# Loading the weights of additional chunks in four pieces, two under way at a time

**Profile.** How to read it: one execution, slowest core, us unless ns; L and a number is a source line. 1 busy time by engine, 2 the same in 40 slices (tenths; PEclk the granted TensorE clock), 3 DMA queues, 4 the chain that set the end, 5 groups by cost and what they waited for, 6 DMA issues and landing times.

```text
span 117.1 us, 3425 instructions
## 1 busy us (share of the span) xinstructions
PE 101.6 (87%) x1337; PEld 84.1 (72%) x1337; DVE 62.2 (53%) x192; ACT 39.2 (33%) x89; POOL 27.0 (23%) x52
## 2 busy tenths in 40 slices
PE   6998995899999999898996929999999979999600
PEld 2475873678689999477996815898998969988400
DVE  0010788897996979788643500462472741744420
ACT  0031447659963434390544420033042130130000
POOL 6000197300040273200201000041140240130531
PEclk9999999999999999999999995999999999999995
DMA  3999499999999999999975960379999810010000
GB/s 65 343 331 391 143 272 456 437 431 442 420 420 425 420 316 249 386 414 437 431 319 128 420 241 7 73 297 386 376 421 359 356 48 0 6 37 6 6 33 29
DMA packets 6245, 31.53 MB, mean 269 GB/s; under 512 B 1598, under 2 KB 2897, under 8 KB 4690
## 3 DMA queue, kind: packets, MB, share of 16 engines
q1 hardware_dynamic: 4082, 28.62, 63.8%
q10 hardware_dynamic: 1856, 2.13, 5.1%
q0 software_dynamic: 288, 0.53, 1.2%
HBM read 30.74 MB, written 0.79 MB: 269 GB/s over the span
## 4 chain that ended last, share of the span: by engine, by line
issue 32%; PE 28%; DVE 10%; POOL 9%; DMA 7%; ACT 5%; ACTq 3%; POOLq 3%; DVEq 0%
PE bank L758 10%; DMA slots<-uv_wT_d 7%; PE bank L953 7%; POOL out L545 4%; POOL rstd L492 4%; PE bank L833 3%; DVE uT L1038 3%; ACTq L587 2%; PE bank L916 2%; POOLq L571 1%; ACT expl L675 1%; PE bank L856 1%; ACT L675 1%; ACT w_room L602 1%; PE bank L924 1%
## 5 line engine op out<-in xcount | busy, mean ns | idle before, releaser
L986 PE MATMUL bank<-slots,v 128*64 128x256 f32 x176 | 24.2, 404 | 2.3 <-issue 2.3
L953 PE MATMUL bank<-xc,slots 128*64 128x64 f32 x704 | 22.6, 223 | 0.9 <-issue 0.9
L953 PEld LDWEIGHTS bank<-xc,slots 128*64 128x64 f32 x704 | 22.0, 138 | 1.3 <-issue 1.0
L986 PEld LDWEIGHTS bank<-slots,v 128*64 128x64 f32 x176 | 16.5, 146 | 6.8 <-issue 4.1
L699 ACT ACTIVATE v<-v 128x256 f32<-128x256 f32 x24 | 9.2, 417 | 31.4 <-DVE v L1287 31.4
L492 POOL TENSOR_TENSOR rstd<-vare,minus_half 128x1 f32<-128x1 f32 x14 | 8.0, 568 | 41.4 <-DVE vare L1033 41.4
L758 PE MATMUL bank<-w_room 128*128 128x512 f32 x54 | 13.6, 399 | 1.3 <-POOL w_room L510 1.0
L758 PEld LDWEIGHTS bank<-w_room 128*128 128x128 f32 x54 | 9.8, 188 | 4.1 <-issue 2.1
L1311 DVE SCALAR_TENSOR_TENSOR rotary<-bank,wt,rotary 128x256 f32<-128x256 f32 x6 | 2.9, 484 | 18.4 <-PE bank L986 18.4
L726 PE MATMUL bank<-slots 128*128 128x256 f32 x48 | 12.0, 396 | 0.6 <-DMA slots<-patchesT_d 0.4
L726 PEld LDWEIGHTS bank<-slots 128*128 128x128 f32 x48 | 9.0, 197 | 3.7 <-DMA slots<-patchesT_d 1.3
(11 more groups left out here) (136 smaller groups left out, 141.9 us busy)
## 6 DMA issues: line engine op xcount, KB each, us to landing
slots<-expert_w_d SPq DMA_DIRECT2D x11, 2048.0 KB, 18.1
ninth<-expert_w_d SPq DMA_DIRECT2D x1, 2048.0 KB, 9.0
slots<-patchesT_d SPq DMA_DIRECT2D x6, 256.0 KB, 6.1
slots<-embed_wT_d ACTq DMA_DIRECT2D x6, 128.0 KB, 4.7
slots<-uv_wT_d ACTq DMA_DIRECT2D x1, 640.0 KB, 8.4
slots<-uv_wT_d SPq DMA_DIRECT2D x1, 512.0 KB, 4.3
slots<-o_wT_d SPq DMA_DIRECT2D x1, 512.0 KB, 4.9
rotary<-expert_b_d SPq DMA_DIRECT2D x2, 256.0 KB, 13.9
```

Of the source, the lines that this page charges most:

```text
L953: mm = pe.matmul(hid_bank(n, c // 4)[at:at + P // 2, c % 4 * CHUNK:(c % 4 + 1) * CHUNK], w1(n)[:, k, c * P + at:c * P + at + P // 2], xc[: ...
L986: mm = pe.matmul(yc_bank(p)[side(n), :], hid[:, p % 2, c, side(n)], w2(2 * p + n)[:, c, :], start=(c == 0), stop=(c == DK - 1))
```

**Timings so far.**

| what | value |
|---|---|
| time, median of 3 runs (lowest to highest) | 118.01 us (117.96 to 118.26) |
| the profiled execution: its time, its span | 118.88 us, 117.1 us |
| TensorE matmul busy | 101.6 us (87%) |
| issues of the four additional weight loads | 62.19, 74.91, 77.27, 82.66 us |
| issue to landing of these, us | 8.7 to 12.3 |
| first matmul with the weights of additional chunks 0, 1 | 89.88, 91.92 us |
| `hidden` of additional chunks 2 and 3 together | from 98.83 us on, 3.98 us |
| instruction fetch, two queues | 13 and 6 packets, 0.21 and 0.05 MB |

**Reference program.**

```python
expert_idx = jnp.argmax(gate_probs, axis=-1)
...
for e in range(n_experts):
    ye = jax.nn.relu(x @ w1[e] + b1[e]) @ w2[e] + b2[e]
    sel = (expert_idx == e)[:, None]
    out = out + jnp.where(sel, ye * expert_w[:, None], 0.0)
```

**Change tried.** Each load of 2 MB is split by columns into four pieces of 512 KB. Pieces 0 and 2 report to one semaphore, pieces 1 and 3 to a second one. SyncE waits for piece 0 before it issues piece 2, and for piece 1 before it issues piece 3. TensorE waits for both semaphores. The loads of the eight fixed chunks stay as they are.

```diff
+PIECES = 4
...
+        in_w_more_odd = [sem(f"in_w_more_odd{m}") for m in range(MORE)]
...
-                sp.dma_start(home(EXP + m), expw[bass.ds(e, 1)].rearrange("a p n -> (a p) n")).then_inc(in_w_more[m], 16)
+                weights = expw[bass.ds(e, 1)].rearrange("a p n -> (a p) n")
+                for piece in range(PIECES):
+                    landed = (in_w_more, in_w_more_odd)[piece % 2][m]
+                    if piece >= 2:
+                        sp.wait_ge(landed, 16 * (piece // 2))
+                    of = slice(piece * WCOLS // PIECES, (piece + 1) * WCOLS // PIECES)
+                    sp.dma_start(home(EXP + m)[:, of], weights[:, of]).then_inc(landed, 16)
...
-                    pe.wait_ge(in_w_more[2 * q], 16)
+                    pe.wait_ge(in_w_more[2 * q], 8 * PIECES)
+                    pe.wait_ge(in_w_more_odd[2 * q], 8 * PIECES)
...
-                    pe.wait_ge(in_w_more[2 * q + 1], 16)
+                    pe.wait_ge(in_w_more[2 * q + 1], 8 * PIECES)
+                    pe.wait_ge(in_w_more_odd[2 * q + 1], 8 * PIECES)
```

**Estimate beforehand.** TensorE was taken to bound the kernel from the sort to the end. 118.0 us, less 4.0 (2.3 idle, 1.7 low clock), plus 0.6 waiting for load 3, gave 114.6 us, 8 in 10 between 113.7 and 118.2.

**Effect.** The edit cost 4.7% of the run time.

| | before | with the change |
|---|---|---|
| time, median (lowest to highest) | 118.01 us (117.96 to 118.26) | 123.98 us (123.06 to 125.1), 4 runs |
| ratio to before, 95% interval | | 1.047 (1.039 to 1.055) |
| profiled execution: time, span | 118.88 us, 117.1 us | 123.79 us, 122.0 us |
| TensorE matmul busy | 101.6 us | 102.5 us |
| first issue of loads 0, 1, 2, 3 | 62.19, 74.91, 77.27, 82.66 us | 62.13, 72.33, 80.52, 91.23 us |

The kernel became slower by 4.7%. The timeline of the changed kernel, 57 to 122 us (start, duration, engine, line, operation, idle before and its releaser), has what answers to the earlier trace rows. The duration of a row of four issues runs from the first issue to the end of the last, so it is the time for which SyncE is held.

The account below looks back on a forecast made before the run.

Parts of the forecast that it names:

- SyncE is held about 5.5 us a load, so load 3 starts at 91: Additional loads: SyncE stays at each until its second piece lands, about 5.5 us; loads 1, 2, 3 start at 74.91, 83, 91.
- Load 3 lands near 100 to 101.5, needed at about 100.8; a wait of 0 to 1 us: TensorE at load 3, needed about 2 us after 98.83: slack of 6 us spent, wait counted as 0.6 us.
- The gain ahead of it: First output, ahead of load 3's need: 2.3 us idle time plus 1.7 us low clock removed, 4.0 us together.
- The half clock behind the wait: TensorE slow again behind a late load 3; named only in the strongest way to slower, with no size of its own.
- the way to slower: The 2.3 us in the first output stay, load 3 lands 1.5 us late, TensorE slow behind it: about 119.5 us; slower 0.17.
- The idle time of 2.3 us is TensorE's instructions fetched behind 2 MB of weights; it goes away: Middle of the first output, up to 69.59 us: instruction fetch stuck behind load 0; removing the idle time saves 2.3 us.
- The pause in the traffic: Near 66.5 us, with at most 1 MB under way: the fetch should get through there, ahead of 67.3 us.
- The half clock costs 1.7 us and goes with the idle time: First output: half clock from 70 to 72 us makes 29 matmuls take 5.14 us instead of 3.4; 1.7 us saved.
- 0.74 on faster: Whole kernel: chance given to its becoming faster by over 0.3%.

**Why the prediction was wrong.**

Loads 0 to 3 are here the four additional weight loads, and chunks 0 to 3 the additional chunks that need them; the first output is TensorE's second matmuls of the first pair of fixed chunks.

**The cause of the outcome.** The change is slower because SyncE, which issues all additional loads in turn, is held inside each load by the limit of two pieces. Loads 1 to 3, which used to overlap, went one after the other: load 3 began at 91.23 us instead of 82.66, and TensorE stood still for 5.85 us and then worked at half clock. With all four pieces issued at once the time was back at 117.55 us (ratio 1.001); with the limit on loads 1 to 3 alone it stayed at 125.24 us; with one piece under way it rose to 144.26 us, and with three it was 115.89 us.

**"SyncE is held about 5.5 us a load, so load 3 starts at 91": the start came out by luck.** SyncE was held 5.69, 8.05 and 6.99 us by loads 1 to 3; load 3 started at 91.23 us. Two errors met. Load 1 is issued when the first output is through. The prediction claimed that this comes earlier, and still let load 1 begin at 74.91 us, where it stood before; it began at 72.33, 2.6 us earlier. And load 2 was held 2.5 us longer than was counted. The way of a piece from issue to landing was taken from one load of 512 KB, 4.3 us; of load 2's first two pieces one took 6.3 us, and the other let SyncE go on only at 88.1 us, 7 us after its issue.

**"Load 3 lands near 100 to 101.5, needed at about 100.8; a wait of 0 to 1 us": this step failed, and it decided the outcome.** The wait was 5.85 us. Chunk 3 was ready at 97.35 us (95.29 + 2.06), 3.5 us earlier than was assumed. The last piece of load 3 was issued at 97.9 us and landed 4.7 us later, and the matmuls began at 103.20. The prediction had granted TensorE a gain ahead of this place, but left the need for load 3 where it stood without the gain. It had also left the start of load 1 there, and these two omissions nearly cancel: 3.5 us at the need against 2.6 us at the start leave 0.9 us. The larger part, some 5 us, is that the time of a load under the limit was too small in the sum. An estimate from the rows: load 1 was held 0.2 us longer than 5.5 us, load 2 2.5 us longer, load 3 landed 11.4 us after its first issue instead of 9.8 (5.5 + 4.3), and 0.6 us passed from the landing to the first matmul. With the 0.9 us this makes 5.8 us.

**The gain ahead of it: 4.0 us counted, 3.5 measured, in part from another place.** At the first output TensorE won 2.6 us, 0.8 of idle time and 1.7 of half clock. Most of the rest is an idle time of 0.80 us, up to 94.98 us in the kernel before, that the changed kernel did not have and the prediction did not name.

**The half clock behind the wait: left out of the sum.** It stood only in the way to slower. Behind the wait the granted clock was 0.50, and the stretch up to the next output took 2.2 us more, the outputs another 0.4 us. With this the loss is 5.85 + 2.6 us, against an expected 0.6.

**"The idle time of 2.3 us is TensorE's instructions fetched behind 2 MB of weights; it goes away": it did not go away, and its cause stays open.** It fell to 1.47 us. The pause in the traffic that was to let the fetch through came (98 GB/s from 66.4 to 67.4 us), and TensorE stopped at 67.2 us all the same. Over the runs the idle time was 2.29 us twice with load 0 as one transfer; with load 0 in four pieces it was 1.75 and 1.47 us with two under way, 1.20 us with all four, 0.65 us with one, and none with three. There was none, too, when load 0 was one transfer issued only after that place. This last run alone would speak for load 0's traffic; the kernel with three pieces under way casts doubt on it, since there load 0 was issued just as early for TensorE as before and 330 to 395 GB/s moved during the first output, if less ahead of it. The two executions without the idle time have in common that they reached the sort later, by 1.7 and 4.2 us. In them the last fixed load had landed (0.2 and 2.8 us earlier) when TensorE began the first matmuls of the second pair; in the six with the idle time it landed 1.1 to 2.0 us after that. No run separates the fixed loads' traffic from load 0's, and no row shows when a fetch begins or ends. The Trainium skill (Runtime: NRT & Kernel Launch, Instruction fetch mechanics) has instructions refilled in blocks of 16 KB, for the most part hidden. The block size agrees (13 packets, 0.21 MB); the hiding does not, if these 2.29 us are a fetch.

**"The half clock costs 1.7 us and goes with the idle time": not borne out.** The changed kernel did gain the 1.7 us (29 matmuls in 3.45 us instead of 5.14), but the kernel with the limit on loads 1 to 3 alone had the same idle time of 2.29 us and full clock behind it (3.45 us). The profiled execution of before had the half clock; it is not a fixed price of that idle time, and should not have stood in the sum at its full size.

**The chances.** 0.74 on faster leaned on these two terms, both from one execution, while the cost was a chain of four loads with three hand-overs, each with an error that adds to the next.

**What to carry to other kernels.**

A limit on how much is under way is paid by the engine that issues: if the wait stands inside the load, everything behind it in that engine's order is held too, and loads that overlapped become a row. Before limiting, work out the start and landing of the last load in the row, with the slowest piece seen and not the typical one. A gain that is claimed moves everything behind it: both the loads that wait for the engine that gains, and the moment at which it needs them. And an idle time whose cause is only read from one trace should not stand at its full size in a sum. Letting load 0 wait for one more step of TensorE cost nothing here (116.05 us, no wait for any load), but it does not show that load 0's traffic was what stopped TensorE.

**What the runs showed of the hardware.**

A piece of 512 KB on SyncE's queue took 3.8 us (median) from issue to landing with one of a load under way, about 4.6 us with two, 5.4 us with three and 8.3 us with four at once. With one under way the ways add up: SyncE was held about 12 us a load. The last pieces of one load overlapped the first of the next, most of all with four at once (load 1 issued from 72.01, load 2 from 76.43 us), so the figures are not of that number of pieces alone. The Trainium skill (DMA: Bandwidth & Descriptors, Anatomy of one DMA — SWDGE (gpsimd) path) gives a fixed part of about 2.0 us and the bytes at 436 GB/s; an estimate from it is 3.2 us for 512 KB. It is stated for another issuing path; the 3.8 us measured here on SyncE's path are 0.6 us above it.

Behind waits of 5.85 and 6.59 us the granted clock stood at 0.50, but an idle time of 2.29 us was followed by half clock in one execution (0.50 from 70 to 72 us) and by full clock in another (1.00 in the same stretch).

An idle time of TensorE of 0.6 to 1.4 us, with no releaser, stood in the first turn of the additional chunks (up to 94.98 us before, up to 92.77 us with all pieces at once) wherever loads 1 to 3 overlapped, and not in the three kernels that limited these loads to one or two pieces. It was not isolated.
